# A two-layer decoder on one core: bank order, router product, maxima and first pieces rearranged

## The chip, the cores and the metric

The kernel runs on one core of a Trainium2 chip, as one program. The metric is the device time of an execution in microseconds (us). The engines are called PE (TensorE, matrix products and transposes), PEld (its weight loads, which overlap with PE), DVE (VectorE), ACT (ScalarE), POOL (GpSimd) and SP (SyncE, which issues most DMAs). Each engine works through its own queue in order; engines meet only by semaphores.

## The reference

Eight sequences of 256 tokens, width 256, fp32, pass through two decoder layers. Each layer has three blocks, and each block is followed by the residual sum and a layer norm over the width. Cut to what is computed:

```python
x = LN(x + multiquery_attention(x))       # layer 0: 8 heads x 128, one shared key and value
x = LN(x + masked_cross_attention(x, ctx, lens))
x = LN(x + ffn0(x))                       # h = x + attn16(rms(x)); h + top2_of_8_experts(rms(h)), F = 512
x = LN(x + scan(b * x, tanh(a)) @ w_out.T + b_out)   # layer 1: a linear scan along the tokens
x = LN(x + attn16(values=ctx, keys=ctx, query=x))    # 16 heads x 16
e = argmax(mean(x, tokens) @ Wr + br)     # one expert of 8 for a whole sequence, F = 1024
x = LN(x + relu(x @ W1[e] + b1[e]) @ W2[e] + b2[e])
```

## The kernel before, in words

"Element" is one of the eight sequences. Everything is unrolled; loops are Python's.

**Layer 0.** A loop over ten bodies (`BODIES0`, b from 0 to 9) is a pipeline: PE's `first_phase(b)` does the eight heads of element b (scores, transposed probabilities, weighted values) and, spread between the heads, the cross attention of element b - 1 and, of element b - 2, the output product (`PROJ`), the norm's transpose (`N2T`), the router's logits (`LOGIT`) and the ranks of the tokens within their experts (`RANK`). `second_phase(b)` does the quads of heads of the third block of element b - 1, the output product of element b's first attention (`outer`) and the projections of element b + 1 (`proj(b + 1, P0 to P4)`: P0 is key and value, P1 to P4 are two query heads each). For the first element, the five projections stand ahead of the loop. In bodies 8 and 9, where there is no element left for the heads, `ahead(n)` does products of layer 1 that need only the context: its keys (`halfT`-like pieces) and values of later elements, n from 0 to 13. DVE takes row maxima, ACT exponentials and copies out of PSUM.

**Experts of layer 0.** When the counts of all tokens are known, a plan sorts tokens by expert, and 39 slots of 128 rows are gathered, multiplied and stored (`slot_x`, `slot_up`, `slot_t`, `slot_down`).

**Layer 1.** A loop over bodies b from -2 to 10 (`BODIES`), again a pipeline. Body b has four windows, one for each quad of four heads (Q = 4b to 4b + 3); a window on PE is: scores of quad Q (`score`), weighted values of quad Q - 2 (`weighted`), `before()`, four dummies while Q is below 8, transposed scores of quad Q - 1 (`scoreT`), the transposes of quad Q's maxima (`turn_max`), `after()`. The functions a0, b0 to a3, b3 fill these places with the other work: of element b + 1 the transposes of x3 (`X3T`), the scan's output product (`SSM`), the transposes of x4 (`X4T`) and the queries (`Q0H`, `Q1H`); of element b - 1 the attention's output product (`PROJ1`) and the transposes of x5 (`X5T`); of element b - 2 the router product (`ROUTE`, columns summed by ACT while it copies x5's transposes) and the expert (`UP` 0 to 3, `DOWN` 0 and 1, the second half of it one body later). The last bodies (b above 7) have no quads of their own, so that the last expert stands alone at the end: this is the tail.

DVE in a body: the residual sum and norm, `max_quad` (sixteen maxima of a quad), `pick` (the choice of the expert), `down_out`, the scan, `add_ps(SSM)` with its statistics, and so on, in a written order. POOL: for each body `residual` sums (x3 + bout, x4 + bo1, x5 + b2), `root` (1/sqrt of a variance), and `gather(b + 3)`, which issues the indirect DMAs that fetch an element's expert rows. SP's queue carries the loads; `expert_load` can start only when the choice is made. 

**Banks.** Two PSUM banks, `F_BANK`, serve all such fills. The order of fills is listed by hand, and the parity of a fill's name picks its bank:

```python
for c, i in order:
    self.at[c, i] = self.end[i % 2]
    self.end[i % 2] += 1
```

`FC.free(pe, c, i)` waits until the fill before it in the same bank has been copied out; `FC.fill` marks the last matmul, and `FC.out` waits for the copy itself. So two fills of the same parity in a row put a copy's time between two products, and fills of alternating parity do not.

**Dummies.** `awake(bank, n)` is n transposes of the identity into a bank that is free, whose result nobody reads; `awake_in` first waits for the bank. They stand in places where PE waits, at the entry of layer 1 and between the layers.

## Time and profile before

| | |
|---|---|
| time, median of 3 runs (lowest to highest) | 1230.15 us (1229.83 to 1230.54) |
| profiled execution: time, span | 1229.3 us, 1227.5 us |
| mean granted clock of PE | 0.974 |
| busy share of the span | PE 93%, PEld 68%, DVE 52%, ACT 40%, POOL 16% |

The span is that of the instructions of one profiled execution; times inside it are counted from its start. The granted clock is the share of full speed at which PE was allowed to run; 1.00 is 2.4 GHz and 0.5 is 1.2 GHz. Where a row ends in brackets, the number there is the time that the engine stood idle before it, and the name behind the arrow is what ended that idle time. A row with x8 is a run of eight instructions of one kind; its second number is their busy time together. Matmul helpers record one line each: `L1087` is every product, `L1112` every pair of transposes, `L1186` the dummies.

### The profile page before, as it was taken

Reading aid. Unit: us, or ns where it says so; the run is one execution under the profiler, and the core shown is the slowest. Engines: PE = TensorE matmul, PEld = TensorE weight load, DVE = VectorE, ACT = ScalarE, POOL = GpSimd, SP = SyncE. Lnnn points to the kernel's source line nnn. Section 1 sums busy time; section 2 is a strip of 40 time slices with the busy share of each in tenths; the row PEclk is TensorE's granted clock in tenths of the full one; section 3 lists DMA queues with packets and bytes.
Section 4 is the critical chain, followed back from the end, with each engine's and each line's share of the span. In section 5 each row is a group of like instructions: output and inputs, shape, how many; then the busy total and the mean of one; then the engine's idle time right before and its main releaser. Section 6 shows DMA issues by size and latency. Waiting matters only on the chain. (4 is left out here: it accounts for less than half of the span.)

```text
span 1227.5 us, 20740 instructions
## 1 busy us (share of the span) xinstructions
PE 1145.1 (93%) x7260; PEld 833.3 (68%) x7260; DVE 632.7 (52%) x2165; ACT 488.7 (40%) x1233; POOL 194.5 (16%) x262
## 2 busy tenths in 40 slices
PE   7999999999999999988799999996788999999986
PEld 6877877777777778676556665665554767777765
DVE  3255757565655657564412111123666787788642
ACT  4364545363554545323222222221343544544531
POOL 0101121211211211320100000003222132312001
PEclk9999999999999999998999999999797899999999
DMA  6101102020202011054411111112111243123222
GB/s 220 57 21 46 42 27 78 27 78 23 81 18 78 27 58 47 18 172 146 133 44 43 44 48 48 43 44 69 41 49 36 92 122 125 50 98 103 79 91 90
DMA packets 56070, 84.58 MB, mean 69 GB/s; under 512 B 9634, under 2 KB 38690, under 8 KB 54818
## 3 DMA queue, kind: packets, MB, share of 16 engines
q1 hardware_dynamic: 52898, 74.87, 18.8%
q0 software_dynamic: 3072, 8.39, 2.1%
q8 instruction: 61, 1.00, 0.3%
q14 instruction: 39, 0.32, 0.1%
HBM read 62.69 MB, written 20.55 MB: 68 GB/s over the span
## 5 line engine op out<-in xcount | busy, mean ns | idle before, releaser
L1087 PE MATMUL bank<-s_w,s_tT 128*128 x312 | 140.5, 593 | 0.8 <-ACT s_tT L989 0.8
L1016 ACT ACTIVATE s_w<-bank,s_mcol 128x256 f32<-128x256 f32 x256 | 96.9, 488 | 72.5 <-PE bank L1087 72.2
L1981 DVE CUSTOM_DVE_ANT_0 s_w<-bank,s_ki 128x256 f32<-128x256 f32 x256 | 90.6, 419 | 12.4 <-PE bank L1087 12.3
L1087 PEld LDWEIGHTS bank<-s_w,s_tT 128*128 128x128 f32 x312 | 56.3, 191 | 56.8 <-issue 56.8
L1087 PE MATMUL bank<-s_xT,s_wq 128*128 128x256 f32 x336 | 86.9, 402 | 3.4 <-ACT s_xT L874 2.3
L856 ACT ACTIVATE s_probs<-bank,s_nmax 128x256 f32<-128x256 f32 x128 | 59.4, 470 | 74.3 <-DVE s_nmax L1806 74.3
L1806 DVE TENSOR_REDUCE s_nmax<-bank 128x2 f32<-128x512 f32 x64 | 44.0, 687 | 61.5 <-PE bank L1087 61.4
L1087 PEld LDWEIGHTS bank<-s_xT,s_wq 128*128 128x128 f32 x336 | 63.8, 200 | 16.8 <-issue 5.9
L1087 PE MATMUL bank<-s_probsT,s_V 128*128 128x256 f32 x256 | 69.1, 393 | 2.8 <-ACT s_probsT L922 1.4
L1087 PE MATMUL bank<-s_KT,s_QT 128*128 128x256 f32 x256 | 66.6, 384 | 1.1 <-ACT s_probs L856 1.1
L1854 DVE TENSOR_REDUCE s_nmp_e<-bank 128x2 f32<-128x512 f32 x64 | 39.8, 684 | 43.3 <-PE bank L1087 43.3
L1087 PE MATMUL bank<-s_wo,s_OT 128*128 128x256 f32 x256 | 60.4, 385 | 0.7 <-ACT s_OT L926 0.7
L1937 DVE TENSOR_TENSOR s_KTo<-bank,s_QTe 128x512 f32<-128x512 f32 x20 | 13.8, 691 | 85.8 <-ACT s_QTe L994 85.8
L1087 PEld LDWEIGHTS bank<-s_wo,s_OT 128*128 128x128 f32 x256 | 46.9, 190 | 11.1 <-issue 5.7
L1087 PE MATMUL bank<-s_probs,s_KTo 32*128 32x256 f32 x512 | 50.5, 417 | 3.8 <-DVE s_nmp_e L1981 2.4
L1937 DVE TENSOR_TENSOR s_VmP<-bank,s_KTe 128x512 f32<-128x512 f32 x19 | 13.1, 691 | 78.2 <-ACT s_KTe L994 78.2
L1087 PEld LDWEIGHTS bank<-s_KT,s_QT 128*128 128x128 f32 x256 | 46.6, 190 | 9.0 <-issue 3.9
L1087 PEld LDWEIGHTS bank<-s_probsT,s_V 128*128 128x128 f32 x256 | 43.7, 190 | 12.3 <-ACT s_probsT L922 8.3
L1087 PE MATMUL bank<-s_KTe,s_QTe 32*128 32x256 f32 x512 | 45.9, 408 | 4.9 <-ACT s_w L1016 2.8
L775 POOL DMA_INDIRECT rows_by_expert<-s_n,s_posu x32 | 32.1, 1002 | 109.3 <-DVE s_posu L1774 102.0
L881 ACT ACTIVATE s_probs<-bank 128x512 f32<-128x512 f32 x32 | 17.4, 594 | 74.6 <-PE bank L1087 74.6
L1815 DVE TENSOR_SCALAR s_probs<-s_probs,s_rr 128x256 f32<-128x256 f32 x128 | 45.6, 398 | 2.3
(298 smaller groups left out, 2314.6 us busy)
## 6 DMA issues: line engine op xcount, KB each, us to landing
s_w<-in_w SPq DMA_DIRECT2D x24, 512.0 KB, 5.5
s_x<-rows_by_expert SPq DMA_DIRECT2D x39, 128.0 KB, 2.0
expert_out<-s_nT SPq DMA_DIRECT2D x39, 128.0 KB, 1.7
s_QT<-in_W SPq DMA_DIRECT2D x16, 256.0 KB, 3.4
s_OT<-in_W SPq DMA_DIRECT2D x4, 1024.0 KB, 6.0
s_w<-in_W SPq DMA_DIRECT2D x16, 256.0 KB, 3.3
s_w<-in_W SPq DMA_DIRECT2D x4, 1024.0 KB, 6.0
s_cT<-in_cT SPq DMA_DIRECT2D x14, 256.0 KB, 3.3
```

The source lines that it names most:

```text
L775: g.indirect_dma_start(rows_d, bass.IndirectOffsetOnAxis(ap=posu[:, j:j + 1], axis=0), n2[:, t, :], None).then_inc(scattered, 16)
L856: ins = a.activation(probs[i % 3][:, t, :], sc_ps[i % 2][:, t, :], ACT.Exp, bias=nmax[:, i % 4, t:t + 1], accum_out=rs0[:, i % 3, t:t + 1])
L881: ins = a.activation(ring0[4 * (Q % 2) + g], hs_ps[g][:], ACT.Exp)
L1016: ins = a.activation(ring1[4 * (Q % 2) + g][:, t, :], hs_ps[g][:, t, :], ACT.Exp, bias=mcol[:, c, t:t + 1])
L1087: return pe.matmul(o, l, rh, start=(k == 0), stop=(k == n - 1))
L1806: v.tensor_reduce(nmax[:, i % 4, :], sc_ps[i % 2][:], AX.X, ALU.max, negate=True).then_inc(smax, 1)
L1815: ins = v.tensor_scalar(probs[k % 3][:, t, :], probs[k % 3][:, t, :], rr0[:, k % 3, t:t + 1], None, ALU.mult)
L1854: ins = v.tensor_reduce(nmp[Q % 2][:, :, 32 * g + spare], hs_ps[g][:], AX.X, ALU.max, negate=True)
L1937: v.tensor_tensor(hid[s % 2], bank[3 + 2 * (s % 2)][:].rearrange("p a b -> p (a b)"), gate[s % 2], ALU.mult).then_inc(b_hid, 1)
L1981: ins = v.tensor_tensor_reduce(junk[g][:, t, :], hs_ps[g][:, t, :], mask1[:], -1.0, BIG, ALU.add, ALU.min, nmp[Q % 2][:, t, 32 * g + spare ...
```

## The change

- **Banks of layer 1.** The names of the fills get other parities: `Q1H`, `SSM`, `PROJ1` and the four `UP` pieces are laid out so that a fill and the one after it mostly lie in different banks; the last two elements get a layout of their own. Where the first down product waited for the copies of all four up pieces, it waits for the first two, and for the other two ahead of its second half.
- **Router product.** In bodies 2 to 6 it moves from behind the transposes of x3 (ahead of the transposed scores) to behind the transposed scores of the body's first window. DVE's `pick` moves behind `down_out`.
- **Maxima first.** In bodies 0 and 1 DVE takes the third quad's maxima before the sum of the scan's output instead of after it.
- **First query pieces.** P3 and P4 of the first element move from ahead of the loop to behind its first and second score products, and their copies on ACT with them. wk0 is issued by ACT's queue; wv0 has a semaphore of its own and is awaited behind the key product.
- **End of layer 0.** `ahead(8)` moves from the sixth step of the last first phase to its first, 14 dummies stand before `N2T` there, and three times 4 dummies are added in `second_phase(8)`.
- **Entry of layer 1.** 24, 24 and 20 dummies between the layers instead of 14, 12 and 14; 14 and 6 instead of 10 and 10 ahead of the scan product in bodies -1 and 0; 26 and none instead of 12 and 12 ahead of x4's transposes.
- **POOL.** The gather of the second element moves from the end of body -2 to behind the x3 sum of body -1. b2 gets its own semaphore.

```diff
-        (X3T, ROUTE, Q1H, V1, SSM, PROJ1, K0H, UP3, X5T) = range(0, 18, 2)
-        (K1H, DOWN1, UP0, UP1, UP2, X4T, Q0H, DOWN0) = range(1, 17, 2)
-        UP1E, DOWN1E = 20, 22
+        (X3T, ROUTE, V1, PROJ1E, K0H, UP0E, UP1E, UP2E, UP3E, X5T, DOWN1) = range(0, 22, 2)
+        (K1H, Q1H, SSM, PROJ1O, UP0O, UP1O, UP2O, UP3O, X4T, Q0H, DOWN0) = range(1, 23, 2)
 
         def UP(c, i):
-            return (UP0, UP1E if c == B - 1 else UP1, UP2, UP3)[i]
+            if c == B - 1:
+                return (UP0O, UP1E, UP2O, UP3E)[i]
+            if c == B - 2:
+                return (UP0O, UP1E, UP2E, UP3O)[i]
+            return (UP0E, UP1O, UP2O, UP3E)[i]
+
+        def PROJ1(c):
+            return PROJ1O if c == B - 1 else PROJ1E
 
         def DOWN(c, t):
-            return (DOWN0, DOWN1E if c == B - 1 else DOWN1)[t]
+            return (DOWN0, DOWN1)[t]
...
-                             (b + 1, SSM), (b - 2, UP0),
-                             (b - 2, UP(b - 2, 1)), (b - 1, PROJ1), (b - 2, UP2),
-                             (b + 1, X4T), (b - 2, UP3), (b + 1, Q0H), (b - 1, X5T), (b - 2, DOWN0)):
+                             (b + 1, SSM), (b - 2, UP(b - 2, 0)),
+                             (b - 2, UP(b - 2, 1)), (b - 1, PROJ1(b - 1)), (b - 2, UP(b - 2, 2)),
+                             (b + 1, X4T), (b - 2, UP(b - 2, 3)), (b + 1, Q0H), (b - 1, X5T), (b - 2, DOWN0)):
...
-            sp.dma_start(wk0[:], A["wk0"]).then_inc(w0_in, 16)
-            sp.dma_start(wv0[:], A["wv0"]).then_inc(w0_in, 16)
+            sp.dma_start(wv0[:], A["wv0"]).then_inc(wv0_in, 16)
...
-                sp.dma_start(c2, A["b2"][bass.ds(e, 1)].rearrange("b n -> (b n)").partition_broadcast(P)).then_inc(exW2_in, 16)
+                sp.dma_start(c2, A["b2"][bass.ds(e, 1)].rearrange("b n -> (b n)").partition_broadcast(P)).then_inc(exb2_in, 16)
...
+                    if b == -1:
+                        gather(1)
...
-                if has(b + 3):
+                if has(b + 3) and b > -2:
...
+            a.dma_start(wk0[:], A["wk0"]).then_inc(w0_in, 16)
...
-            for i in (P0, P1, P2, P3, P4):
+            for i in (P0, P1, P2):
...
+                    if b == 0 and i < 2:
+                        copy_p(0, (P3, P4)[i])
...
+                    if c == 0:
+                        pe.wait_ge(wv0_in, 16)
...
+                    if b == 0 and i < 2:
+                        pe.wait_ge(wq_in[2 + i], 16)
+                        proj(0, (P3, P4)[i])
...
+                    if b == B + 1 and i == 0:
+                        ahead(8)
...
                     if b == B + 1 and i == 5:
-                        ahead(8)
                         ahead(9)
+                        awake_in(FA, b - 2, N2T, 14)
...
                     outer(b, 0, 6)
+                if b == B:
+                    awake_in(FA, 0, AHEAD + 5, 4)
...
+                if b == B:
+                    awake_in(FA, B - 1, PROJ, 4)
...
                     turn_max(HA, q + 3)
+                if b == B:
+                    awake_in(FA, B - 1, PROJ, 4)
...
-                        pe.wait_ge(exW2_in, 32 * (c + 1))
-                        FC.out(pe, c, UP3)
+                        pe.wait_ge(exW2_in, 16 * (c + 1))
+                        FC.out(pe, c, UP(c, 1))
                     FC.free(pe, c, i)
...
+                if part == 1 and t == 0:
+                    FC.out(pe, c, UP(c, 2))
+                    FC.out(pe, c, UP(c, 3))
...
+            def route(c):
+
+                FC.out(pe, c, X5T)
+                FC.free(pe, c, ROUTE)
+                for d in range(D2):
+                    ins = mm(FC.ps(ROUTE)[0:1, 0, 0:E], msum[:, d:d + 1], wr[:, d, :], d, D2)
+                FC.fill(ins, ROUTE)
...
                     scoreT(HC, Q - 1, tops)
+                if Q % NQ == 0 and has(Q // NQ - 2) and has(Q // NQ + 1):
+                    route(Q // NQ - 2)
...
-                    if has(b - 2):
-
-                        FC.out(pe, b - 2, X5T)
-                        FC.free(pe, b - 2, ROUTE)
-                        for d in range(D2):
-                            ins = mm(FC.ps(ROUTE)[0:1, 0, 0:E], msum[:, d:d + 1], wr[:, d, :], d, D2)
-                        FC.fill(ins, ROUTE)
+                    if has(b - 2) and not has(b + 1):
+                        route(b - 2)
...
-                        awake_in(FC, b + 1, SSM, 10)
+                        awake_in(FC, b + 1, SSM, 14 if b < 0 else 6)
...
-                        if -1 <= b < 1:
-                            awake_in(FC, b + 1, X4T, 12)
+                        if b == -1:
+                            awake_in(FC, b + 1, X4T, 26)
...
-            awake(bank[0], 14)
+            awake(bank[0], 24)
             pe.wait_ge(yk_in[0], 32)
-            awake(bank[0], 12)
+            awake(bank[0], 24)
             pe.wait_ge(comb, 1)
-            awake(bank[0], 14)
+            awake(bank[0], 20)
...
+            def late_sum(b):
+                return 0 <= b < 2
+
+            def scan_sum(c):
+
+                v.wait_ge(x3b_ok, c + 1)
+                add_ps(c, SSM, xb[:], r[:])
+                stats(nC, 2 * c + 1, 2 * c + 1, r)
...
                     max_quad(4 * b)
-                if has(b - 2):
+                if has(b - 2) and not has(b + 1):
                     pick(b - 2)
                 if has(b - 3):
                     down_out(b - 3, 0)
+                if has(b - 2) and has(b + 1):
+                    pick(b - 2)
...
-                if has(b + 1):
-                    v.wait_ge(x3b_ok, b + 2)
-                    add_ps(b + 1, SSM, xb[:], r[:])
-                    stats(nC, 2 * (b + 1) + 1, 2 * (b + 1) + 1, r)
+                if has(b + 1) and not late_sum(b):
+                    scan_sum(b + 1)
...
                     max_quad(4 * b + 2)
+                if has(b + 1) and late_sum(b):
+                    scan_sum(b + 1)
```

## Rows read from the trace of the kernel before

**Rows 1.** Stretches: us, busy us of PE, PEld, DVE, ACT, POOL, clock, DMA, GB/s.

```profile
560.00:605.00 45.00, 36.03 (x236) 26.81 (x234) 23.42 (x79) 12.13 (x27) 6.03 (x6) 0.89 0.37 120
860.00:874.00 14.00, 10.55 (x50) 7.22 (x53) 8.84 (x31) 4.75 (x8) 7.71 (x10) 0.51 0.30 87
925.00:932.00 7.00, 7.00 (x30) 4.90 (x34) 2.40 (x7) 2.86 (x8) 0.00 (x0) 0.51 0.07 19
942.00:960.00 18.00, 14.80 (x99) 8.43 (x92) 10.87 (x52) 5.68 (x15) 6.13 (x8) 0.62 0.37 109
960.00:1140.00 180.00, 175.91 (x1397) 128.94 (x1397) 138.74 (x564) 92.28 (x242) 45.37 (x61) 0.98 0.31 95
1181.20:1219.80 38.60, 33.58 (x156) 27.28 (x152) 10.91 (x38) 7.55 (x20) 5.57 (x8) 1.00 0.33 105
```

**Rows 2.** Dummies alone (line 1186), one stretch: PE, PEld, clock, DMA.

```profile
840.00:860.00 20.00, 7.75 (x62) 6.84 (x62) 1.00 0.23 69
```

**Rows 3.** Timeline of the start, PE and DVE.

```profile
5.27 2.04 PE L1087 MATMUL bank<-s_xT,s_wk 128*128 128x256 f32 x4 [5.27 <-DMA s_wv<-in_wv]
...
14.21 0.29 DVE L1619 TENSOR_SCALAR s_bke<-s_bk,s_even,s_ind_e 128x2 f32<-128x2 f32 x1 [10.45 <-DMA s_wr<-in_wr]
...
15.70 1.97 PE L1087 MATMUL bank<-s_xT,s_wq 128*128 128x256 f32 x8 [0.78 <-ACT s_QT L869]
...
18.56 0.69 DVE L1806 TENSOR_REDUCE s_nmax<-bank 128x2 f32<-128x512 f32 x1 [3.36 <-PE bank L1087]
...
20.45 1.10 PE L1087 MATMUL bank<-s_KT,s_QT 128*128 128x256 f32 x4 [1.06 <-ACT s_probs L856]
```

**Rows 4.** Timeline of the end of layer 0, PE and DVE.

```profile
577.20 3.54 PE L1087 MATMUL bank<-s_wom,s_nT 128*128 128x256 f32 x8 [1.60 <-DVE s_nT L1686]
...
585.27 0.66 PE L1112 MATMUL bank<-s_ident,s_n 128*128 128x128 f32 x4 [1.07 <-DVE s_n L1718]
...
589.91 0.17 DVE L1744 TENSOR_TENSOR s_cnt<-s_sel 128x16 f32<-128x16 f32 x1
...
591.00 0.51 PE L1087 MATMUL bank<-s_cnt,s_upper 128*128 128x8 f32 x4
```

**Rows 5.** Timeline of the entry of layer 1, POOL and PE.

```profile
849.49 0.18 POOL L799 COPY s_gidx<-s_yu_all 128x4 uint32<-128x4 uint32 x1
...
855.25 1.42 POOL L810 TENSOR_TENSOR s_xb<-s_x,s_bx 128x256 f32<-128x256 f32 x2
...
858.81 0.73 POOL L747 TENSOR_TENSOR s_nc_rstd<-s_nc_ve,s_half 128x2 f32<-128x2 f32 x1 [2.15 <-DVE s_nc_ve L1650]
...
860.36 1.12 PE L1112 MATMUL bank<-s_ident,s_x 128*128 128x128 f32 x4 [3.82 <-DVE s_x L1633]
...
870.72 1.09 PE L1112 MATMUL bank<-s_ident,s_x 128*128 128x128 f32 x4 [1.20 <-ACT s_QTo L1024]
...
885.50 1.13 PE L1087 MATMUL bank<-s_probs,s_KTo 32*128 32x256 f32 x8 [0.98 <-DVE s_nmp_e L1981]
```

**Rows 6.** Timeline of body 3 around the router product, PE and DVE.

```profile
987.10 0.24 PE L1087 MATMUL bank<-s_wr,s_msum 128*1 128x8 f32 x4 [1.02 <-ACT s_tT L1049]
...
987.28 2.03 PE L1087 MATMUL bank<-s_probs,s_KTo 32*128 32x256 f32 x16
...
987.70 0.42 DVE L1981 CUSTOM_DVE_ANT_0 s_w<-bank,s_ki 128x256 f32<-128x256 f32 x1
```

**Rows 7.** PE's timeline in the tail.

```profile
1186.95 1.97 PE L1087 MATMUL bank<-s_n,s_QT 128*128 128x256 f32 x8 [1.08 <-ACT s_wo L1035]
...
1195.12 0.63 PE L1112 MATMUL bank<-s_ident,s_h 128*128 128x128 f32 x4 [1.02 <-ACT s_wo L1035]
...
1204.56 7.14 PE L1087 MATMUL bank<-s_n,s_w 128*128 128x256 f32 x32 [0.68 <-DVE s_wqm L1990]
```

**Rows 8.** SP's queue in the tail: the last expert's first weights issued.

```profile
1199.19 0.59 SPq L660 DMA_DIRECT2D s_w<-in_W  x1
```

**Rows 9.** DMA issues from 1160 us: kind, count, KB, us to landing.

```profile
s_w<-in_W SPq DMA_DIRECT2D x4, 256.0 KB, 3.3
```

More of the change, by code:

```diff
@@ L278, in build @@
         w0_in = sem("w0_in")
+        wv0_in = sem("wv0_in")
         wq_in = [sem(f"wq_in{i}") for i in range(4)]
@@ L359, in build @@
         exW2_in = sem("exW2_in")
+        exb2_in = sem("exb2_in")
         f_r = sem("f_r")
@@ L833, in _ @@
                 if has(b - 2):
-                    g.wait_ge(exW2_in, 32 * (b - 1))
+                    g.wait_ge(exb2_in, 16 * (b - 1))
                     residual(x5, experts[b % 2][3], rF[b % 2], f_r)
@@ L1373, in _ @@
             pe.wait_ge(consts, 13)
-            for k, i in enumerate((P0, P1, P2, P3, P4)):
+            for k, i in enumerate((P0, P1, P2)):
                 if i == P0:
-                    pe.wait_ge(w0_in, 16 * 2)
+                    pe.wait_ge(w0_in, 16)
                 else:
@@ L1560, in b2 @@
                         pe.wait_ge(o_ok, 2 * B + 2 * b)
-                        lin(FC, b - 1, PROJ1, oT1[(b - 1) % 2], wo1)
+                        lin(FC, b - 1, PROJ1(b - 1), oT1[(b - 1) % 2], wo1)
                     if has(b - 2):
@@ L2080, in _ @@
                     v.wait_ge(x4b_ok, b)
-                    add_ps(b - 1, PROJ1, x4b[(b - 1) % 2], r5)
+                    add_ps(b - 1, PROJ1(b - 1), x4b[(b - 1) % 2], r5)
                     stats(nA, b - 1, b - 1, r5)
```

## The prediction

> **What bounds the kernel now.** I read the page first: TensorE (PE) is busy 93% of the span, as the table above has it. A row of stretches says where the other 7% lies [rows 1]: from 960 to 1140 us, the steady part of the second layer, PE is busy 175.91 of 180 us and there is next to nothing to win; the places with holes are the end of the first layer, the entry of the second (843 to 960) and its tail. The same rows give the granted clock: 0.51 (the lower level, 1.2 GHz) in 860 to 874 and in two stretches of 7 us of which one is shown, 0.62 in 942 to 960, 0.89 at the end of the first layer. So the losses there are of two kinds, waits and work at half clock. Then I read PE's timeline with its bracketed waits for each place, and the other engines' beside it.
>
> **The change part by part.** The sum is made against the profiled execution, 1229.3 us (span 1227.5 and 1.8 around it); the median shown is 0.85 above it.
>
> *A. First query pieces.* The first matmul starts at 5.27 when wv0 lands [rows 3]; with wk0 issued from ScalarE's (ACT) queue and wv0 awaited only before its own matmuls it starts about 1 us earlier. That alone is not worth it, since another wait is next: VectorE (DVE) stands until the constants have landed, 14.21, and its constant work runs to about 15.2 [rows 3]. One DMA fewer on SP's queue ahead of them brings that 0.47 forward (the issue of wk0), so the first maximum can start at 14.75 instead of 18.56. From there: maximum 0.69 and exponentials about 1.2 (18.56 + 0.69 to PE's 20.45), then ACT's copy of the fourth piece, which now stands behind these exponentials and costs the fifth piece's bank 0.78, then the fifth projection 1.97, all from rows: 14.75 + 0.69 + 1.2 + 0.6 + 1.97 = 19.2, where before the third score product began at 20.45. Gain 1.3. Lower bound -0.5 (PE stands some 2 us before the fifth piece, and the clock could fall), upper bound 3 (if DVE's constants were no limit, all PE work up to there would end at 17.4: 20.45 less the waits of 0.78 and 1.06 and the 1.1 of the start).
>
> *B. End of the first layer.* The expert plan hangs on a chain: the last attention product (577.20, after a wait of 1.60, 3.54 us at half clock against 1.97 for eight such matmuls at full clock), norm, transpose (585.27), logits, choice (counts on DVE done 590.08), rank product (591.00) [rows 4]. The rank product comes 0.9 after its counts, because PE is in a key product at half clock. The change puts a value product into the wait of 1.60, 14 dummy transposes into the wait before 585.27, and three times 4 into waits of 0.4 to 0.6. 0.89 over 45 us is some 10 us at half clock, worth 5. If the clock holds: product 1.6, logits 0.4, rank 0.9, and the score and value products ahead of it some 1.7, together 4.6; four dummies take 0.5 and fit. I take 3.5, as one half-clock stretch may stay; bounds 0.5 and 4.9.
>
> *C. Entry of the second layer.* (1) The gather of the second element is put behind the residual sum of the first. GpSimd's (POOL) sum ran 855.25 to 856.67 behind gather issues that began at 849.49 [rows 5]. Now the sum ends near 851.8 and the gather at 851.8 + 5.74 = 857.6; the root, before at 858.81, starts then. Gain 1.2 on the transpose at 860.36. (2) Q1H gets the other bank from X3T: three waits of 1.20, one shown. In the first element it is free (1.2); in the second DVE's maxima end where the waiting product starts (0); in the third it stands ahead of a router wait of 1.02, and I take 1.5 of the 2.2. (3) Maxima ahead of the sum in two elements: two waits of 0.98 and 0.97, one shown [rows 5], gain 2.0; what is later is x4, by 1.9 us of sum and statistics behind 2.8 of maxima, which in the first element the second score and weighted products cover. (4) Sixteen dummies fewer in body 0, twelve before x4's transpose and four before the scan product, at 7.75/62 = 0.125 each [rows 2]: 2.0. The added ones (10, 12, 6, 4, 14) stand in waits, of which 3.82 before 860.36 is the largest: nothing. (5) The clock. PE did 10.55 us of work in 860 to 874, 7.00 in each of two stretches, and 14.80 in 942 to 960, of which at 0.62 about 11 were at half clock; half of 35.6 is 17.8, but much of that PE work lies beside DVE's maxima. What is on the chain (first transpose, query product, score and weighted products, the output product at 927) I put at 9.6 as an estimate, and take half, 5, since later windows get only four dummies. Sum 1.2 + 1.2 + 1.5 + 2.0 + 2.0 + 5 = 12.9; bounds 3.2 (only 1 and 4) and 17.5 (all 9.6).
>
> The dummies work only if transposes hold the clock. In 840 to 860 the dummies alone are 7.75 us of PE's 20, 62 of them, and the granted clock is 1.00, the upper level of 2.4 GHz [rows 2]; it is found low after PE has stood 3.82 [rows 5]. The Trainium skill (TensorE: Matmul & The Clock Gate, Part 4: PE-mode transpose) says that transposes do not count as busy for the clock gate; by that rule all added dummies would be idle time, and the trace speaks against it. It is a rival below.
>
> *D. Router product behind the transposed scores, bodies 2 to 6.* It looks like 5 waits of 1.02, one shown. But the product behind it cannot end sooner: its second half waits for the quad's last maximum, which ends 987.70 + 0.42 = 988.12, and a half takes 1.13 (885.50): 989.25, where the row ends (987.28 + 2.03) [rows 5, 6]. So in bodies 3 to 6 the wait only moves, and the 0.18 of the router product itself (987.28 - 987.10) comes out from under it: -0.7, less about 0.2 for the halves' slack. Choice on DVE comes later, by 0.7 of work ahead of the next query sum, and the expert's load hangs on the key loads queued before it on SP: 0. Clock 0.98 over 180 us is 7 us at half, worth up to 3.4 if it went. I take -0.5, bounds -0.9 and +3.
>
> *E. Tail.* From 1181.2 to 1219.8 PE is idle 38.60 - 33.58 = 5.02 [rows 1]: six waits, the longest 1.08, all for a bank just used or for the last activation of a group ([rows 7] has three), and all six edited: pieces alternate, the last halves get different banks, the down product needs only half of the activations. What is next: x5's norm may hold the transpose at 1195.12 (between 0 and 1.02 of its wait stay; I leave 0.4); the last expert's first weights, issued 1199.19, landing 3.3 later, are needed at 1204.56, 2.1 to spare [rows 7 to 9]. The router product, and with it the issue, moves up by the three waits ahead of it (one of 0.68 as at 1204.56, 1.08 and 0.62), 2.4; the need by five of the six, 5.0 - 1.0 - 0.4 = 3.6. That leaves 0.9. Gain 5.0 - 0.4 = 4.6, all of it at the end; bounds 3.3 and 5.0. Other renamings (wv0's, b2's semaphores) cost nothing: same order on their queues.
>
> Sum: 1.3 + 3.5 + 12.9 - 0.5 + 4.6 = 21.8; 1229.3 - 21.8 = 1207.5, and 0.85 more for the median: 1208.4. The bounds add up to 5.6 (-0.5 + 0.5 + 3.2 - 0.9 + 3.3) and 33.4 (3 + 4.9 + 17.5 + 3 + 5), that is 1224.6 and 1196.8.
>
> **Rivals.** (Times with the 0.85.) (R1) The clock does not come back; waits alone go: A 1.3, B 1.0, C 7.9, D -0.5, E 4.6 = 14.3, time 1216. For it: two of the half-clock stretches followed narrow score products with short waits, which stay. (R2) The clock holds everywhere: 1.3 + 4.9 + 17.5 + 2 + 4.6 = 30.3, 1200. Against it: DVE-bound waits of 1 to 2 us remain in bodies 1 and 2. (R3) Waits change places: DVE's chains bound the entry (C 3) and weights the tail (E 3), with B 1: 7, 1223. Against it: DVE is busy only 0.34 to 0.63 of the three stretches of the entry [rows 1]. (R4) Transposes do not hold the clock: R1's gain less some 4 us, as the work between 847 and 860 then runs at half too: 10.3, 1220. This is the rule of the Trainium skill named above; [rows 2] speak against it. (R5) Slower: without its twelve dummies body 0 loses the clock for longer. Each us at half clock costs at most 0.5; now about 41 us between 860 and 960 are at half (14 + 7 + 7 + 13). With waits alone worth 14.3 it would have to be at half for 29 us more, 70 of the 100, for no gain; all of the entry at half gives up to 1216 + 29 = 1245. Against it: body -1 gets the most dummies, and the second layer's later bodies stay warm without any.
>
> **Chances.** Forecast 0.46 (own range 1203 to 1213), R1 0.22, R2 0.12, R3 0.10, R4 0.03, R5 0.07. The range 1198 to 1220 leaves out R3's far half, R5 and the end of R2. A measurement here tells a change of about 0.2% (2.5 us) from none. Faster by more than that: all but R5 and a part of R3, 0.91; within it 0.04; slower 0.05.
>
> **What would show it.** A: third score product near 19.2 with a wait on ACT's copy before the fifth piece. B: ranks some 4 us earlier and no clock of half before the experts. C: x4's first transpose 1.2 earlier against the last expert; granted clock above 0.8 in the first 100 us of the second layer. D: bodies of 38.6 to 38.8 us, the wait of 1.02 gone and one of the same length before or inside the transposed scores. E: PE without gaps over 0.5 from the last weighted product to the end. I am wrong if the clock rows of the entry stay as they are (then R1), or if new waits on x4 or on weights appear there or in the tail (R3).

## The result: 17.6 us faster, and the profile after

The changed kernel took 1212.57 us (median of three runs, 1212.01 to 1212.86) against 1230.15; the ratio is 0.9852 (95% interval 0.9833 to 0.9872). Forecast were 1208.4, a gain of 21.8. The profiled execution took the same 1212.57, its span is 1210.8, and the mean granted clock 0.981 in place of 0.974. On other chips the executions of one kernel lie up to 1.4% apart, and so the later comparisons rest on traces as much as on medians.

The first row of the profile's page says that PE's busy time stayed the same in sum (1145.1 before) and that the span lost idle time (engine, busy us, share of the span, instructions):

```profile
PE 1145.8 (95%) x7316; PEld 837.0 (69%) x7316; DVE 631.5 (52%) x2165; ACT 488.3 (40%) x1233; POOL 194.6 (16%) x262
```

Stretches with the same work in both kernels, cut at the same instructions: end of layer 0 up to the rank product; "the entry" from x4's first transposes to the second maxima of body 2; the steady bodies from there to the first maxima of body 7; the tail up to PE's last product. Columns as in [rows 1]. After:

```profile
540.30:588.07 47.77, 44.58 (x337) 33.14 (x338) 26.30 (x87) 15.81 (x32) 5.94 (x6) 0.97 0.48 158
857.84:943.19 85.35, 71.58 (x569) 46.73 (x569) 63.18 (x263) 37.70 (x94) 25.20 (x33) 0.92 0.17 49
943.19:1132.36 189.17, 185.32 (x1448) 134.91 (x1447) 141.82 (x584) 92.19 (x241) 45.12 (x61) 0.96 0.31 94
1132.36:1203.18 70.82, 67.90 (x448) 52.41 (x444) 31.80 (x128) 27.55 (x74) 8.48 (x12) 1.00 0.33 109
```

and before:

```profile
540.00:591.00 51.00, 45.33 (x310) 32.60 (x311) 26.28 (x87) 15.91 (x32) 5.93 (x6) 0.90 0.47 150
860.36:959.11 98.75, 82.14 (x585) 52.56 (x585) 63.69 (x263) 36.78 (x90) 25.08 (x33) 0.79 0.16 47
959.11:1144.40 185.29, 181.20 (x1450) 132.62 (x1446) 142.74 (x584) 93.08 (x243) 45.37 (x61) 0.98 0.30 93
1144.40:1219.82 75.42, 68.70 (x448) 52.08 (x444) 31.78 (x128) 27.55 (x74) 8.51 (x12) 1.00 0.32 102
```

The entry gained 13.4 (98.75 - 85.35), and x4's first transposes themselves another 1.0 against the work ahead of them; the tail gained 4.6, the end of layer 0 3.2; the steady bodies lost 3.9, at a clock of 0.96 where before it was 0.98.

The start. The first product waits for wk0 alone; the fifth query piece waits 2.02 for ACT's copy; the third score product comes at 18.99, before at 20.45 [rows 3]:

```profile
4.23 2.05 PE L1100 MATMUL bank<-s_xT,s_wk 128*128 128x256 f32 x4 [4.23 <-DMA s_wk<-in_wk]
...
17.19 1.97 PE L1100 MATMUL bank<-s_xT,s_wq 128*128 128x256 f32 x8 [2.02 <-ACT s_QT L880]
18.99 1.03 PE L1100 MATMUL bank<-s_KT,s_QT 128*128 128x256 f32 x4
```

The end of layer 0, answering to [rows 4]: the attention product has no wait and takes 1.89, the dummies fill 1.69 of the wait before the norm's transposes, and the rank product comes at 588.07:

```profile
576.21 1.89 PE L1100 MATMUL bank<-s_wom,s_nT 128*128 128x256 f32 x8
...
579.66 1.69 PE L1201 MATMUL bank<-s_ident 128*128 128x128 f32 x14
582.63 0.65 PE L1127 MATMUL bank<-s_ident,s_n 128*128 128x128 f32 x4 [1.27 <-DVE s_n L1752]
...
588.07 0.81 PE L1100 MATMUL bank<-s_cnt,s_upper 128*128 128x8 f32 x4
```

The entry, answering to [rows 5]: POOL's sum stands ahead of the gather, x4's transposes wait 0.23 behind their dummies, x3's transposes of the second element and the product behind the second maxima have no wait:

```profile
848.84 1.41 POOL L817 TENSOR_TENSOR s_xb<-s_x,s_bx 128x256 f32<-128x256 f32 x2 [0.85 <-DVE s_x L1667]
```

```profile
857.84 0.66 PE L1127 MATMUL bank<-s_ident,s_x 128*128 128x128 f32 x4 [0.23 <-DVE s_x L1667]
...
865.19 0.60 PE L1127 MATMUL bank<-s_ident,s_x 128*128 128x128 f32 x4
...
879.53 1.13 PE L1100 MATMUL bank<-s_probs,s_KTo 32*128 32x256 f32 x8
```

The router product in body 4, answering to [rows 6]: the wait of 1.02 is gone, one of 0.81 and one of 0.15 stand before the two halves of the transposed scores, and the product follows them:

```profile
1011.48 0.66 PE L1127 MATMUL bank<-s_ident,s_x 128*128 128x128 f32 x4
1012.95 1.13 PE L1100 MATMUL bank<-s_probs,s_KTo 32*128 32x256 f32 x8 [0.81 <-DVE s_nmp_e L2015]
1014.24 1.13 PE L1100 MATMUL bank<-s_probs,s_KTo 32*128 32x256 f32 x8 [0.15 <-DVE s_nmp_e L2015]
1015.30 0.25 PE L1100 MATMUL bank<-s_wr,s_msum 128*1 128x8 f32 x4
1015.48 0.69 PE L1176 MATMUL bank<-s_ident,s_nmp_e 128*128 128x128 f32 x2
```

The tail, answering to [rows 7]: in its last 35 us, where PE stopped six times before, it stops twice, 0.47 for x5's norm and 0.74 for the last expert's down weights:

```profile
1180.29 0.65 PE L1127 MATMUL bank<-s_ident,s_h 128*128 128x128 f32 x4 [0.47 <-DVE s_h L1667]
...
1188.20 7.07 PE L1100 MATMUL bank<-s_n,s_w 128*128 128x256 f32 x32
1196.01 7.17 PE L1100 MATMUL bank<-s_w,s_wo 128*128 128x256 f32 x32 [0.74 <-DMA s_w<-in_W]
```

Those weights (1 MB) were issued at 1188.02 and took 7.9 us:

```profile
1188.02 0.54 SPq L670 DMA_DIRECT2D s_w<-in_W  x1
```

```profile
s_w<-in_W SPq DMA_DIRECT2D x1, 1024.0 KB, 7.9
```

### The profile page after: what moved, and what is told of

It is laid out like the page before. It is cut to its first block and busy times, and to the rows that moved or that the text cites. A ratio compares the mean times of both kernels' runs of the same rounds, so it can differ in the third digit from the quotient of the medians.

```text
span 1210.8 us, 20860 instructions
## 1 busy us (share of the span) xinstructions
PE 1145.8 (95%) x7316; PEld 837.0 (69%) x7316; DVE 631.5 (52%) x2165; ACT 488.3 (40%) x1233; POOL 194.6 (16%) x262
## 5 line engine op out<-in xcount | busy, mean ns | idle before, releaser
L1888 DVE TENSOR_REDUCE s_nmp_e<-bank 128x2 f32<-128x512 f32 x64 | 39.8, 685 | 43.2 <-PE bank L1100 43.2
L1971 DVE TENSOR_TENSOR s_KTo<-bank,s_QTe 128x512 f32<-128x512 f32 x20 | 13.8, 692 | 87.6 <-ACT s_QTe L1007 87.6
L1100 PEld LDWEIGHTS bank<-s_wo,s_OT 128*128 128x128 f32 x256 | 46.9, 190 | 11.1 <-issue 5.7
```

What stands on the lines that cost most here:

```text
L1100: return pe.matmul(o, l, rh, start=(k == 0), stop=(k == n - 1))
L1888: ins = v.tensor_reduce(nmp[Q % 2][:, :, 32 * g + spare], hs_ps[g][:], AX.X, ALU.max, negate=True)
L1971: v.tensor_tensor(hid[s % 2], bank[3 + 2 * (s % 2)][:].rearrange("p a b -> p (a b)"), gate[s % 2], ALU.mult).then_inc(b_hid, 1)
```

## The experiments

All are edits of the changed kernel, and the last is that kernel once more. They ran in three groups of four, one chip to a group, each with runs of the kernel before on the same chip: median 1230.04 in the first group, 1231.25 in the second, 1233.53 in the third. "The entry" is the stretch above, 98.75 us before and 85.35 after; each run's trace is one execution.

**1. The start as before.**

```diff
+            sp.dma_start(wk0[:], A["wk0"]).then_inc(w0_in, 16)
             sp.dma_start(wv0[:], A["wv0"]).then_inc(wv0_in, 16)
...
-            for k, i in enumerate((P0, P1, P2)):
+            for k, i in enumerate((P0, P1, P2, P3, P4)):
```

> The changed kernel with part A alone undone (five query pieces ahead of the loop again, wk0 from SP's queue). Theory 1 (the start's gain was given back by the clock): the third score product comes 1.5 us later, at about 20.45, but the half-clock stretch that the changed kernel has at 507 to 514 us, in work that no part of the change touches, is not there, as it was not before; the quads of body 7 of the first layer then start within 0.3 us of the changed kernel's, and the whole time is 1212 to 1213, the same within 0.2%. Theory 2 (the start's gain is lasting, the stretch at 507 is there in any case): 1.5 us longer, 1214.1.

Measured: 1215.67 us, ratio 0.9862 (0.9806 to 0.9917). The third score product came at 19.43, not at 20.45:

```profile
19.43 1.10 PE L1097 MATMUL bank<-s_KT,s_QT 128*128 128x256 f32 x4 [1.06 <-ACT s_probs L866]
```

The 24 query matmuls ahead of it took 5.34 us where the kernel before had 6.11. So two executions of the same start differ by 1.0, most of the 1.3 that the edit was to bring. Over the twelve traces that have the new start, those of the changed kernel included, the third score product stands at 18.4 to 20.4, mean 19.4; in six of them PE is at half clock at about 18 to 21, behind the wait of 2 us. The half-clock stretch of 507 to 514 stood at 513 to 517 here, so neither theory's condition came about.

**2. Fourteen dummies early.**

```diff
                 if following:
                     proj(b + 1, P0)
+                if b == 0:
+                    awake_in(FA, 1, P1, 14)
```

> The changed kernel with 14 dummy transposes (about 1.5 us of added PE work) between the first two projections of the second element, where PE has no gap. Theory 1 (where PE falls to half clock hangs on when a stretch of narrow products begins): from there to 500 us the kernel is in step with the kernel before to about 0.1 us, so the half-clock stretch at 507 is gone and the 1.5 us are won back by 540: time 1212 to 1213, no change for 1.5 us more work. Theory 2 (the stretch at 507 comes from the work itself): 1.5 us longer, 1214.1.

Measured: 1216.17 us, ratio 0.9887 (0.983 to 0.9945). Theory 1 is not borne out. In step with the kernel before to 0.3 us (it asked for 0.1), this kernel still ran the narrow products behind 507 at half clock (2.96 and 1.94 us in place of 2.02 and 1.07):

```profile
507.47 2.96 PE L1100 MATMUL bank<-s_KTo,s_QTo 32*128 32x256 f32 x16
510.37 1.94 PE L1100 MATMUL bank<-s_OT,s_VmP 128*32 128x256 f32 x16
```

The next run, with the same instructions there and the same wait of 0.37 ahead of them, reached the same product 0.02 us earlier and ran at full clock:

```profile
507.45 2.02 PE L1100 MATMUL bank<-s_KTo,s_QTo 32*128 32x256 f32 x16
509.40 1.07 PE L1100 MATMUL bank<-s_OT,s_VmP 128*32 128x256 f32 x16
```

So at a place that can lose the clock, whether it does is not settled by the instructions there and their timing. In the changed kernel's profiled execution this place lost 1.8 us in layer 0, in code that the change does not touch; in the second trace of the same kernel (run 12) it ran at full clock.

**3. The router product back.**

```diff
-                if Q % NQ == 0 and has(Q // NQ - 2) and has(Q // NQ + 1):
-                    route(Q // NQ - 2)
...
-                    if has(b - 2) and not has(b + 1):
+                    if has(b - 2):
                         route(b - 2)
```

> The changed kernel with part D alone undone (router product ahead of the transposed scores, choice ahead of the down sum). Prediction's D: the four steady bodies get shorter by 0.1 to 0.2 us each, 0.5 in all: 1212.1. Theory of the half-clock stretches: the move lets the first transposed scores run in two halves with a stop of 0.15 between them, after a stop of 0.81, and each such body has one stretch at half clock (1.7 us each, three of them after the change, two before); with the router product back one stretch less: 1210.5. If the move was worth 1.02 us in each body, as it looks, 5 us longer: 1217.

Measured: 1211.63 us, ratio 0.9827 (0.9774 to 0.9879), which does not separate it from the changed kernel. The steady bodies had three stretches at half clock (10.2 us) against four (13.6) in the changed kernel's first trace and 7.5 us in its second (run 12): nothing shows that the router sets their number.

**4. Four dummies in the wait of 0.81.**

```diff
-                if 0 <= Q < 8:
+                if 0 <= Q < 8 or quad(Q) and Q % NQ == 0 and has(Q // NQ + 1):
```

> The changed kernel with four dummies more in the first window of bodies 2 to 6, in the wait of 0.81 us ahead of the transposed scores. If the half-clock stretches of the steady bodies (974, 1015, 1056 us, and the one at 944) follow from PE standing there: those stretches go and the time falls by 3 to 5 us, to 1208 to 1209.5. If the stretches follow from the narrow products before it and not from the stop, they stay, and the time is 1212.6, or 0.2 longer per body where the dummies don't fit: 1213.6.

Measured: 1208.23 us, ratio 0.9802 (0.9751 to 0.9853). The steady bodies took 182.65 us in place of 189.17, with no half-clock stretch left (first row: the stretch, columns as above):

```profile
943.76:1126.41 182.65, 180.54 (x1464) 132.01 (x1463) 142.25 (x584) 91.93 (x241) 45.16 (x61) 1.00 0.32 97
```

```profile
1009.30 0.60 PE L1201 MATMUL bank<-s_ident 128*128 128x128 f32 x4
1010.28 1.13 PE L1100 MATMUL bank<-s_probs,s_KTo 32*128 32x256 f32 x8 [0.37 <-DVE s_nmp_e L2015]
```

In the twelve traces without dummies in this wait, that of the kernel before among them, the steady bodies spent 6.8 to 17.1 us at half clock; in this one and in that of run 11, which has them too, none. The first theory holds: PE's stop ahead of the transposed scores is what the clock fell behind, and dummy transposes in it keep the clock.

**5 and 6. The entry's dummies as before; the entry's waits as before.**

```diff
-                        awake_in(FC, b + 1, SSM, 14 if b < 0 else 6)
+                        awake_in(FC, b + 1, SSM, 10)
...
-                        if b == -1:
-                            awake_in(FC, b + 1, X4T, 26)
+                        if -1 <= b < 1:
+                            awake_in(FC, b + 1, X4T, 12)
```

with 14, 12 and 14 again between the layers; and, as the other kernel,

```diff
-        (K1H, Q1H, SSM, PROJ1O, UP0O, UP1O, UP2O, UP3O, X4T, Q0H, DOWN0) = range(1, 23, 2)
+        (K1H, NOFILL, SSM, PROJ1O, UP0O, UP1O, UP2O, UP3O, X4T, Q0H, DOWN0) = range(1, 23, 2)
...
-                return 0 <= b < 2
+                return False
...
-                    if b == -1:
-                        gather(1)
```

where Q1H gets an even name and `gather(1)` is back at the end of body -2.

> The changed kernel with the dummies of the entry of the second layer as before (14, 12, 14; 10 and 10; 12 and 12), all waits and banks as changed. Theory 1 (more than half of the entry's 12.8 us is the clock, which the dummies hold): PE is at half clock again from x4's first transposes on, and the stretch from there to the first transposes of body 2's third maxima gets 5 to 8 us longer, the time 1218 to 1220. Theory 2 (the waits removed carry the gain, the dummies only fill): 1.5 us longer, which is the sixteen dummies back in body 0: 1214.

> The changed kernel with its dummies, but with the waits of the entry as before: Q1H in the bank of X3T again, the sum ahead of the third maxima again, the gather of the second element at the end of body -2 again. Prediction: 1.2 + 1.5 + 2.0 = 4.7 us longer, 1217.3. Theory 1 of the changed trace (waits of the entry fell by 3.8 us in all, the clock gave 7): 3 to 4 us longer, 1215.5 to 1216.5. Theory 2 (with the waits back PE falls to half clock too, dummies or not): 7 us and more longer, 1220.

Measured: 1215.15 us, ratio 0.9878 (0.9835 to 0.9921), and 1235.58 us, ratio 1.0023 (0.9996 to 1.0051). The entry without the added dummies:

```profile
857.52:946.81 89.29, 74.73 (x585) 49.50 (x585) 63.40 (x263) 36.80 (x91) 25.30 (x33) 0.90 0.18 50
```

and with the dummies but the old waits:

```profile
858.97:957.10 98.13, 81.97 (x570) 50.27 (x568) 62.76 (x263) 36.69 (x90) 25.20 (x33) 0.77 0.16 43
```

In run 6 theory 2 was right: with the waits back the whole gain of the entry goes (98.13 against 98.75 before) and the clock with it, in spite of all dummies. Run 5 does not decide: its entry is 3.9 us longer than in the changed kernel's first trace, where theory 1 asked for 5 to 8 and theory 2 for 1.5, and shorter than in the second (91.01, run 12). Both show what the gather does: from x3's first transposes to x4's it took 10.01 us before (860.36 - 850.35), 9.03 after (857.84 - 848.81), 9.03 in run 5 (857.52 - 848.49) and 10.02 in run 6 (858.97 - 848.95), where the gather is back. In run 6 the new place of Q1H also lengthens the later bodies (195.6 us for the steady ones), so its whole time says more than the three waits; the entry ahead of them does not suffer from that.

**7. The tail as before.**

```diff
-                return (UP0O, UP1E, UP2O, UP3E)[i]
...
-                        FC.out(pe, c, UP(c, 1))
+                        FC.out(pe, c, UP(c, 3))
+                        FC.out(pe, c, UP(c, 2))
...
-                if part == 1 and t == 0:
-                    FC.out(pe, c, UP(c, 2))
-                    FC.out(pe, c, UP(c, 3))
```

> The changed kernel with the tail's part undone: the up pieces and the output product of the last two elements in the general layout, and the first down product waiting for the copies of all four up pieces. Prediction: 4 to 4.6 us longer, 1216.6 to 1217.2, with waits of 0.6 to 1.1 back in the tail. Rival (the last expert's weights bound the tail, since the down weights now land 0.74 after PE stands waiting for them): what is lost ahead of the router product is lost, but what is lost behind it is hidden by that load, so 2 to 3 us longer, 1215.

Measured: 1219.49 us, ratio 0.9894 (0.9855 to 0.9933). The tail took 3.7 us more than the 70.82 of the changed kernel, with five waits of 0.68 to 1.02, and stands 0.9 below that of before:

```profile
1134.03:1208.53 74.50, 68.43 (x448) 52.16 (x444) 31.80 (x128) 27.54 (x74) 8.49 (x12) 1.00 0.32 103
```

That is between the prediction and its rival, nearer to the prediction. The new tail took 69.8 to 71.3 us in all traces that have it but that of run 6, whose later bodies were disturbed (75.3).

**8. The end of layer 0 as before.**

```diff
-                    if b == B + 1 and i == 0:
-                        ahead(8)
...
+                        ahead(8)
                         ahead(9)
-                        awake_in(FA, b - 2, N2T, 14)
...
-                if b == B:
-                    awake_in(FA, B - 1, PROJ, 4)
```

> The changed kernel with part B alone undone (the value product of the wait back at its old place, no dummies added at the end of the first layer). Prediction: ranks 3.2 to 3.5 us later against the last score product of body 7, and the time 1215.8. Rival (the experts behind it then start without the half-clock stretch that the changed kernel has at 602 to 606 us, worth 1.1): 2 us longer, 1214.6.

Measured: 1215.14 us, ratio 0.9872 (0.983 to 0.9915). The old waits are back, but PE ran through them at full clock. Of the three half-clock stretches of the kernel before one is left, at 583.7 to 587.2, and the changed kernel has it too, at 585.3 to 588.7:

```profile
574.47 2.00 PE L1100 MATMUL bank<-s_wom,s_nT 128*128 128x256 f32 x8 [1.62 <-DVE s_nT L1712]
...
580.99 0.66 PE L1127 MATMUL bank<-s_ident,s_n 128*128 128x128 f32 x4 [1.07 <-DVE s_n L1744]
...
586.33 0.86 PE L1100 MATMUL bank<-s_cnt,s_upper 128*128 128x8 f32 x4
```

From the attention product to the ranks it took 11.86 us (586.33 - 574.47), the changed kernel 11.86 too (588.07 - 576.21), the kernel before 13.80 [rows 4]. From the cut at 540, which takes in the waits ahead, it took 47.66 here (586.33 - 538.67) and 47.81 in the changed kernel (588.07 - 540.26). The eleven other traces with the edit have 11.9 to 13.0 between the two products. Neither expectation held: the same code as in the kernel before gave the gain that the edit was credited with. Whether the edit makes a slow draw like 13.80 rarer, two traces without it cannot say.

**9 and 10. Q1H's bank as before in the first three elements; the sum before the maxima.**

```diff
+        def Q1H(c):
+            return Q1HE if c < 3 else Q1HO
```

(Q1HE an even name, Q1HO the odd one), and as the other kernel

```diff
-                return 0 <= b < 2
+                return False
```

> The changed kernel with the bank of Q1H as before in the first three elements only (bodies 0 to 2; the later bodies keep the changed banks, which the run with all waits back did not). Prediction: 1.2 + 0 + 1.5 = 2.7 us longer from the first maxima of the second layer to those of body 3. Theory 1 (each wait also decides whether PE falls to half clock behind it): more than its length, 4 to 8 us longer in the entry, with half-clock stretches of 25 us and more between 857 and 960 in place of 17. Theory 2 (the waits are their length and no more; the 14 us that the entry lost with all waits back came from the sum ahead of the maxima): 1.2 to 2.7 us.

> The changed kernel with the sum of the scan's output ahead of the third maxima again in bodies 0 and 1. Prediction: two waits of about 0.98 come back ahead of the transposed scores, 2.0 us longer in the entry, 1214.6. Theory 1 (a wait there lets PE fall to half clock): 4 to 8 us longer in the entry. Rival (DVE's statistics then come earlier, so that x4's transposes of bodies 1 and 2 lose their waits of up to 0.45): 1.0 to 1.5 us longer.

Measured: 1217.36 us, ratio 0.987 (0.9825 to 0.9916), and 1215.68 us, ratio 0.986 (0.9816 to 0.9904). The entry of the first and of the second:

```profile
857.93:950.10 92.17, 77.65 (x569) 49.35 (x569) 62.51 (x263) 37.30 (x92) 25.21 (x33) 0.83 0.17 49
```

```profile
856.42:945.94 89.52, 73.01 (x568) 47.13 (x569) 63.14 (x263) 37.64 (x94) 25.20 (x33) 0.90 0.17 47
```

Against the changed kernel's first trace these are 6.8 and 4.2 us more, as theory 1 has it in both runs; against its second trace (run 12, 91.01) they are 1.2 more and 1.5 less, and so neither run decides. One thing run 9 does show. The first of Q1H's waits is back, and yet the transposes of the first maxima come 8.58 behind x4's (866.51 - 857.93):

```profile
865.00 0.63 PE L1130 MATMUL bank<-s_ident,s_x 128*128 128x128 f32 x4 [1.20 <-ACT s_QTo L1040]
866.51 0.44 PE L1179 MATMUL bank<-s_ident,s_nmp_e 128*128 128x128 f32 x2 [0.45 <-DVE s_nmp_e L2018]
```

In run 12, without that wait, it is 8.58 too (866.37 - 857.79), since PE then stands for DVE's maxima:

```profile
866.37 0.44 PE L1176 MATMUL bank<-s_ident,s_nmp_e 128*128 128x128 f32 x2 [1.66 <-DVE s_nmp_e L2015]
```

**11 and 12. Dummies in the waits that are left; the changed kernel once more.**

```diff
+                        if c == 0:
+                            awake_in(FC, 1, X3T, 8)
...
-                    awake_in(WC, Q, TURN, 4)
+                    awake_in(WC, Q, TURN, 14 if Q == 1 else 4)
...
+                        if b < 1:
+                            awake_in(FC, b + 2, X3T, 6)
```

with 10 each ahead of the first two score products of body 1, and the edit of run 4.

> The changed kernel with dummies in the waits that are left: four in the first window of bodies 2 to 6 (as in the run with dummies in the steady bodies), 6 behind x4's first two transposes, 8 ahead of the first score product, 14 in place of 4 in the second window, 10 ahead of the first and the second score products of body 1. Theory (waits carry the clock's falls, and a wait filled with transposes is no wait to the clock): the half-clock stretches between 857 and 960 shrink from 17 us to under 8, the steady bodies have none, and the time is 1204 to 1206, below the run with dummies in the steady bodies alone. Rival (the stretches follow the narrow 32-row products, not the waits): steady bodies without stretches as there, the entry unchanged or up to 1 us longer: 1208 to 1209.

> The changed kernel itself once more, beside the others of this call, as the measure for them and for how far one execution's trace differs from another's. Time 1212 to 1215, as the chips differ. If the place of half-clock stretches is set by the program alone, they stand where they stood (507 to 514, 602 to 606, 17 us between 857 and 947, one in each of bodies 3 to 5); if it is partly chance, the two executions differ by 2 us or more at body 3 while the work between is the same.

Measured: 1209.76 us, ratio 0.9801 (0.9757 to 0.9844), and 1212.18 us, ratio 0.9818 (0.9771 to 0.9864). The entry with more dummies, then that of the changed kernel in its second trace:

```profile
858.20:942.04 83.84, 72.91 (x623) 49.68 (x623) 63.51 (x263) 37.76 (x94) 25.31 (x33) 0.98 0.18 52
```

```profile
857.79:948.80 91.01, 78.51 (x568) 49.85 (x568) 62.87 (x263) 36.40 (x90) 25.20 (x33) 0.82 0.18 48
```

The same program spent 85.35 us there in one execution and 91.01 in another, at clocks of 0.92 and 0.82, and reached the second maxima of body 2 at 943.19 and at 948.80: the places of the half-clock stretches are partly chance. In the other six kernels that leave the entry's waits and dummies as changed (runs 1 to 4, 7 and 8; 3 and 4 touch its last body) it took 85.4 to 89.5. Against that spread 89.29 (no added dummies) and 89.52 (sum first) are no difference, 92.17 (Q1H) lies 1.2 outside it, and 98.13 (all three waits back) far outside. In time, on the same chip, the medians of runs 9 and 10 lie 5.2 and 3.5 above that of run 12, with ranges that overlap its own. With more dummies the stretch is 1.5 shorter than the shortest, and its clock the highest, with 3.4 us at half clock; the steady bodies took 182.66, as in run 4, with none. So the theory of run 11 holds in the trace; in time only two of its six executions reach 1204 to 1206. In time runs 11 and 12 do not separate; in granted clock they do: 0.986 to 0.991 in the six executions of run 11, 0.976 to 0.986 in the six of run 12. Run 11 is the fastest of its group by median, and run 4 of its own; both are ahead of the changed kernel in the trace by what the clock gives in the steady bodies.

## Why the prediction was right in its sum, and where its steps failed

The range and the direction held. 17.6 of the 21.8 came on the first chip; on the chip of the third group the medians differ by 21.4 (1233.53 - 1212.18). In the two profiled executions the lead of the changed kernel goes like this: 1.5 at the third score product, 1.7 lost in layer 0 (the products behind 507), 3.2 won at its end, 1.4 lost up to the second layer (0.3 ahead of the experts, most of the rest in the first expert products, at half clock at 602 to 606), 1.0 and 13.4 won in the entry, 3.9 lost in the steady bodies, 4.6 won in the tail: 16.6. The three losses, 7.0, lie in work that the sum left alone but for D's 0.5, and are for the most part half clock. How near the sum came is in part luck: in the second trace of the same kernel the entry gained 7.7 and not 13.4, and the steady bodies lost 0.9 and not 3.9. The steps:

- **A (1.3).** The product came at 18.99 where 19.2 was forecast, with the wait on ACT's copy; DVE's first maximum started at 14.81 (14.75 forecast). But with the old start it came at 19.43, and in half of the traces with the new one PE falls to half clock there, the risk that was put into the lower bound. What is left of the term is 0 to 1; a row of one execution of the start was taken for a fixed time.
- **B (3.5): failed.** The trace shows 3.2, but run 8 shows the same ranks without the edit. The three half-clock stretches of [rows 4] were how that execution fell out, not what its waits must cost. "If the clock holds" was the right condition; that the edit brings it about is not shown, and the sign "no clock of half before the experts" did not come (585.3 to 588.7).
- **C (12.9): right in size, its split failed.** The first trace shows 13.4 and 1.0, 14.4; the second 7.7 and 1.0 (98.75 - 91.01). The first lies above the forecast, the second near rival R1's 7.9; over the eight traces that leave the entry as changed, mean 87.6, the gain is 11.1 and 1.0, against one trace of the kernel before. The step that failed is (5), which gave the clock to the dummies that were added and priced each wait at its own length. Without the added dummies the gain stays within that spread; with them and the waits back it goes, and of that loss of 12.8 us against the first trace 10.4 are PE's own busy time (81.97 - 71.58) at a clock of 0.77 in place of 0.92, only 2.4 are standing. Waits 1 to 3 together were priced at 5.9 (1.2 + 1.2 + 1.5 + 2.0); with the gather's 1.0 ahead of the stretch they hold 8 to 14. The gather gave 1.0 of its 1.2. Step (2) failed in the first element: the 1.2 that it took for free only changed places, to DVE's maxima (run 9). The other shares are not settled: Q1H alone moved the entry by 1.2 more than the spread in one trace, the sum alone did not. The sixteen dummies fewer of step (4) were put back only together with the other edits of run 5.
- **D (-0.5): right in the product's place, wrong in the clock.** From x3's transposes to the transposes of the maxima it took 4.00 us (1015.48 - 1011.48) after and 3.82 before (989.24 - 985.42):

```profile
985.42 0.66 PE L1112 MATMUL bank<-s_ident,s_x 128*128 128x128 f32 x4
...
989.24 0.44 PE L1161 MATMUL bank<-s_ident,s_nmp_e 128*128 128x128 f32 x2
```

  That is the 0.18 per body of the forecast. The rest of the 3.9 that the steady bodies lost is half clock, 13.6 us of it against 7.0 before, and run 3 shows that this comes with the router product at its old place too. The forecast left the clock as it was and gave bodies of 38.6 to 38.8 us; from one router product to the next it took 39.8 to 40.5 (975.47 to 1015.30 and 1055.74 to 1096.21), and 38.8 where the clock held, in run 4 (973.84 to 1012.62).
- **E (4.6): right in sum, by two errors.** The tail gained 4.6. The remaining wait on x5 is 0.47 (0.4 forecast); the wait of 0.74 on the down weights (0 to 0.73 in the other traces with this tail) was not foreseen, since only the first weights were followed, and the sign "PE without gaps over 0.5" did not come. Against that, six stops cost more than their 5.02 of idle time: 5.02 - 0.47 - 0.74 = 3.8 of idle time went, and 0.8 of PE's busy time with it (68.70 - 67.90), since a run of eight products, for one, takes 1.97 behind a stop and 1.89 without.

Rivals: R1 (waits only, 1216) has the time of run 12's executions with a low clock (1216.81 at 0.977); its condition, a clock in the entry that does not come back, failed in the first trace (0.92, before 0.79) and nearly held in the second (0.82). R2 (1200) is out of reach for the change, though run 11 comes to 1204.5 in its best execution. R3 came in part: Q1H's first wait changed places, the tail waits for weights, and x4 and x3 of later elements wait 0.45 and 0.76 for their norms (at 920.64 and 931.75); but the entry gained more than R3's 3, and the tail 4.6. R4 fell: the steady bodies had 7 to 14 us at half clock in both traces of the changed kernel and none in both runs (4 and 11) in which only transposes were put into their waits. The Trainium skill (TensorE: Matmul & The Clock Gate, Part 4: PE-mode transpose) says that the full clock does not engage for transposes, which do not count as PE-busy in the same way; these two runs do not agree with it. R5's mechanism, body 0 losing the clock for want of twelve dummies, was not seen; run 6 is what slower by the clock looks like.

## What to carry to other kernels

Where PE can lose its clock, a short wait can cost more than its length (run 6), and a wait taken away can come back behind another engine (run 9): look at what ends next, take the wait away by another bank or another order, and put dummies into the waits that stay; in the steady bodies four were enough. A half-clock stretch in one profile is a draw, not a cost: before a gain is credited to an edit, look at the same place in a second execution. In a chain of edits, undo each one by itself; here two of five, the start (A) and the end of layer 0 (B), had no effect of their own that the traces could tell from chance.

## What was not expected of the hardware

The same narrow products, reached 0.02 us apart behind the same wait, ran at 1.2 GHz in one execution and at 2.4 GHz in the other. The time of an execution goes with its mean granted clock: on one chip the kernel before took 1226.52 us at 0.978 and 1239.69 at 0.962, the changed kernel 1207.27 at 0.986 and 1216.81 at 0.977. And the landing of a transfer could not be read in the profile before where two transfers raise one semaphore: the down weights and b2 shared one, and showed 6.0 us, while data still moved at 236 GB/s from 6.0 to 7.0 us after the issue (1208.70 to 1209.70); with a semaphore of their own the down weights showed 7.9.
